# A two-layer gated-attention block: other PSUM banks, a residual and a bias through TensorE, fewer powers, and half of a rounding pass on GpSimd

## What was changed

- **Banks.** bankV is gone and bankD has two banks. `k_kq`, `k_vv` and `k_kk` of a group now use one bank after the other piece's copies are out: bankK, and for groups 1 and 2 (`EARLY`) one of the two bankD, which stage D does not need yet. Stage D uses the pair bankD, but for groups 5 and 7 (`LATE`) the pair bankS, once all groups are through stage A. `d_t4` and `d_up` wait for the last group that used the same pair (`before(g)`).
- **Residual by TensorE.** `b_xnt` makes a second copy of the transposed rows with b2 added (xnTb), and `b_down` adds xnTb through a product with the identity into the same accumulation. `b_tgtb` and `b_y` go; `b_stat2` and `b_u` read bankB, and `b_up` of the next group waits for `u_ready`.
- **Powers.** `d_pow4` and `d_pow5` make the root alone. top and root stand in one tile (tr), and the reciprocal that `scale` does anyway runs over both, so `dequant` takes the inverse root from it.
- **Rounding pass.** `d_t5` becomes `d_t50` on VectorE (first tile) and `d_t51` on GpSimd (second tile).
- **Start.** The first loads are cut smaller and the weights for K come first, `s_center` is split in two, its copies (`s_wqc`, `s_wqc1`) go from VectorE to ScalarE, `s_fill` stands first on GpSimd, and TensorE does six products of a constant tile (`s_warm`) ahead of all.
- **Orders.** All four strings are new.

The core of the diff (the strings cut to their last lines):

```diff
 PE_ORDER = (
...
-    "c_s.6 c_o.6 b_down.7 d_ht0.4 d_ht1.4 d_down.4 d_t4.5 d_up0.5 d_up1.5 c_t.7 c_qq.7 c_s.7 d_ht0.5 d_ht1.5 d_down.5 "
-    "d_t4.6 d_up0.6 c_o.7 d_up1.6 d_ht0.6 d_ht1.6 d_down.6 d_t4.7 d_up0.7 d_up1.7 d_ht0.7 d_ht1.7 d_down.7 ")
...
+    "b_up.7 d_t4.5 c_s.6 d_up0.5 d_up1.5 c_o.6 b_down.7 c_t.7 c_qq.7 d_ht0.4 d_ht1.4 c_s.7 d_down.4 c_o.7 d_t4.6 d_ht0.5 "
+    "d_ht1.5 d_up0.6 d_up1.6 d_down.5 d_t4.7 d_up0.7 d_up1.7 d_ht0.6 d_ht1.6 d_down.6 d_ht0.7 d_ht1.7 d_down.7 ")
...
+LATE = (5, 7)
+EARLY = (1, 2)
...
-        bS, bK, bV = bank("bankS", 2), bank("bankK"), bank("bankV")
-        bB, bC, bD = bank("bankB", 2), bank("bankC"), bank("bankD")
+        bS, bK = bank("bankS", 2), bank("bankK")
+        bB, bC, bD = bank("bankB", 2), bank("bankC"), bank("bankD", 2)
+        def pair(g):
+            return bS if g in LATE else bD
+        def kbank(g):
+            return bD[:, g - 1, :] if g in EARLY else bK[:, 0, :]
...
             def k_vv(g):
...
-                if g:
-                    pe.wait_ge(v1_ready, g)
-                    pe.wait_ge(vbd_ready, g)
+                pe.wait_ge(kbd_ready, g + 1)
+                pe.wait_ge(qT_ready, g + 1)
...
             def k_kk(g):
                 pe.wait_ge(ld_wkk, 16)
-                pe.wait_ge(kbd_ready, g + 1)
-                pe.wait_ge(qT_ready, g + 1)
+                pe.wait_ge(v1_ready, g + 1)
+                pe.wait_ge(vbd_ready, g + 1)
...
             def b_down(g):
...
-                        m = mm(bB[:, 1, tile(t)], hT[g % 2][:, c, tile(t)], w2[:, c, :], start=c == 0, stop=c == FC - 1)
+                        mm(bB[:, 1, tile(t)], hT[g % 2][:, c, tile(t)], w2[:, c, :], start=c == 0, stop=False)
+                    m = mm(bB[:, 1, tile(t)], xnTb[g % 2][:, tile(t)], ident, start=False, stop=True)
...
             def d_t4(g):
                 pe.wait_ge(t4_ready, g + 1)
-                if g:
-                    pe.wait_ge(hqT_ready, T * g)
...
+                if g == LATE[0]:
+                    pe.wait_ge(att_ready, G)
+                elif before(g) is not None:
+                    pe.wait_ge(hqT_ready, T * before(g) + T)
...
-            def b_y(g):
...
-            def d_t5(g):
+            def d_t50(g):
                 dve.wait_ge(qf_ready[1], g + 1)
...
+            def d_t51(g):
+                pool.wait_ge(qf_ready[1], g + 1)
+                behind(pool, t5T_done, g, 2, T)
+                Q.tensor_scalar(t5[g % 2][:, 1, :], z[g % 3][:, 1, 0:F], small["qf1"][g % 2][:, 1:2], RND, ALU.mult, ALU.add).then_inc(t5_ready[1], 1)
...
-                Q.tensor_tensor(small["unroot0"][g % 2][:, :].unsqueeze(2), mv[4][g][:, :, 1:2], mhalf[:, 0:T].unsqueeze(2), ALU.pow).then_inc(unroot_ready[0], 1)
```

More of the change, by code:

```diff
@@ L267, in s_vmean, with s_warm @@
                 pe.wait_ge(vsum_ready, 2)
-                mm(bD[:, 0, 0:2], ones[:, :], vsum[:, :]).then_inc(vmean_ready, 1)
+                pe.wait_ge(wqc_ready, 2)
+                mm(bC[:, 0, 0:2], ones[:, :], vsum[:, :]).then_inc(vmean_ready, 1)
+            def s_warm(_):
+                pe.wait_ge(filled, 1)
+                for _ in range(6):
+                    mm(bD[:, 1, 0:P], ones[:, :], ones[:, :])
             def k_kq(g):
@@ L406, in d_up @@
                 pe.wait_ge(xqT_ready, g + 1)
-                if t == 0:
-                    pe.wait_ge(v1_ready, G)
-                    pe.wait_ge(vbd_ready, G)
-                    if g:
-                        pe.wait_ge(res_ready, T * g)
-                mm((bD if t else bV)[:, 0, :], xqT[g % 2][:, tile(t)], v1q[:, :]).then_inc(up1_done, 1)
+                if not t and before(g) is not None:
+                    pe.wait_ge(res_ready, T * before(g) + T)
+                mm(pair(g)[:, t, :], xqT[g % 2][:, tile(t)], v1q[:, :]).then_inc(up1_done, 1)
             def d_up0(g):
@@ L436, in d_down @@
                     for c in range(FC):
-                        m = mm(bV[:, 0, tile(t)], hqT[g % 2][:, t, c, :], v2q[:, c, :], start=c == 0, stop=c == FC - 1)
+                        m = mm(pair(g)[:, 0, tile(t)], hqT[g % 2][:, t, c, :], v2q[:, c, :], start=c == 0, stop=c == FC - 1)
                 m.then_inc(dn1_done, 1)
@@ L653, in d_z @@
                 dve.wait_ge(ld_rows, 16)
-                behind(dve, t5_ready, g, 3, T)
-                V.scalar_tensor_tensor(z[g % 3][:, t, 0:F], (bD if t else bV)[:, 0, :], small["deq0"][g % 2][:, t:t + 1], row("b1_1"),
+                behind(dve, t5_ready[t], g, 3)
+                V.scalar_tensor_tensor(z[g % 3][:, t, 0:F], pair(g)[:, t, :], small["deq0"][g % 2][:, t:t + 1], row("b1_1"),
                                        ALU.mult, ALU.add).then_inc(z_ready, 1)
@@ L674, in d_deq1 @@
                 dequant(1, g)
-            def d_t5(g):
+            def d_t50(g):
                 dve.wait_ge(qf_ready[1], g + 1)
                 behind(dve, t5T_done, g, 2, T)
-                for t in range(T):
-                    V.tensor_scalar(t5[g % 2][:, t, :], z[g % 3][:, t, 0:F], small["qf1"][g % 2][:, t:t + 1], RND,
-                                    ALU.mult, ALU.add).then_inc(t5_ready, 1)
+                V.tensor_scalar(t5[g % 2][:, 0, :], z[g % 3][:, 0, 0:F], small["qf1"][g % 2][:, 0:1], RND, ALU.mult, ALU.add).then_inc(t5_ready[0], 1)
             def d_res(g):
@@ L689, in d_res @@
                 for t in range(T):
[L690 removed]
+                    V.scalar_tensor_tensor(res[g % 2][:, t, :], pair(g)[:, 0, t * P:(t + 1) * P], small["deq1"][g % 2][:, t:t + 1], x3b[g % 3][:, t, :],
                                            ALU.mult, ALU.add).then_inc(res_ready, 1)
@@ L734, in k_qT @@
                 behind(act, s_done, g, 4)
-                copy(qT[g % 4][:, :], bK[:, 0, GT:2 * GT], qT_ready, scale=HD ** -0.5)
+                copy(qT[g % 4][:, :], kbank(g)[:, GT:2 * GT], qT_ready, scale=HD ** -0.5)
             def k_v(g):
@@ L803, in d_xqt @@
                 behind(act, up1_done, g, 2, T)
-                copy(xqT[g % 2][:, :], bD[:, 0, 0:GT], xqT_ready, bias=-RND)
+                copy(xqT[g % 2][:, :], pair(g)[:, 1, 0:GT], xqT_ready, bias=-RND)
             def d_gelu(g):
@@ L823, in d_ht @@
                 behind(act, dn1_done, g, 2)
-                copy(hqT[g % 2][:, t].rearrange("p c r -> p (c r)"), (bD if t else bV)[:, 0, :], hqT_ready, bias=-RND)
+                copy(hqT[g % 2][:, t].rearrange("p c r -> p (c r)"), pair(g)[:, t, :], hqT_ready, bias=-RND)
             def d_ht0(g):
```

155 lines of the change are left out of this document (83 added, 72 removed), and 96 rows, old and new, of tables (ACT_ORDER, DVE_ORDER, PE_ORDER, POOL_ORDER).

## The program it belongs to

```python
x = x + tanh(g_xattn[0]) * L0_xattn(ctx, layernorm(x))      # stage A: 8 heads of 16, softmax, keys and values from ctx
x = x + tanh(g_ffn[0])   * L0_ffn(layernorm(x))             # stage B
x = x + tanh(g_xattn[1]) * L1_xattn(layernorm(x), ctx, ctx) # stage C: rotated q and k, decay mask, no softmax
x = x + tanh(g_ffn[1])   * L1_ffn(layernorm(x))             # stage D

def L0_ffn(tgt):                       # only expert 0 counts
    x = tgt + relu(tgt @ w1 + b1) @ w2 + b2
    return (x - mean(x)) * rsqrt(var(x) + 1e-5) * gamma + beta

def L1_ffn(x):                         # two bit-linear layers
    h = gelu(bitlinear(x, w1, b1)); return bitlinear(h, w2, b2)

def bitlinear(x, w, b):                # rmsnorm, rows rounded to 8 bits, weights to -1, 0, 1
    scale = 127 / max(|rmsnorm(x)|); q = round(rmsnorm(x) * scale) / scale
    return q @ ternary(w).T + b
```

## The kernel as it stood

| | |
|---|---|
| median of two runs | 165.54 us (164.5 and 166.59) |
| the profiled execution | 166.24 us |
| its span | 164.4 us |
| busy: TensorE products, weight loads | 128.9, 104.4 us |
| busy: VectorE, ScalarE, GpSimd | 131.8, 102.2, 98.3 us |
| mean granted clock of TensorE | 0.941 |
| largest part of the chain that ended last | TensorE 55%, VectorE 16% |

### Its profile

The page is one execution under the profiler, slowest core; times in us unless marked ns, Lnnn a source line. Parts: engine busy times, 40 slices in busy tenths (PEclk is TensorE's granted clock), DMA queues, the critical chain, the costliest instruction groups (busy, mean ns, idle before and its releaser), DMA issues.

```text
span 164.4 us, 3765 instructions
## 1 busy us (share of the span) xinstructions
PE 128.9 (78%) x1149; PEld 104.4 (64%) x1156; DVE 131.8 (80%) x446; ACT 102.2 (62%) x241; POOL 98.3 (60%) x176
## 2 busy tenths in 40 slices
PE   0698989999999999999999999758868745608042
PEld 0376757788798798788878879646847525306041
DVE  0218891489999999999999999999999989585731
ACT  1364767586697477999699689458376361353611
POOL 7557081353366973897375976968877956165030
PEclk9999999999999999999999999999999997765855
DMA  5999200000000000000000000000010000000000
GB/s 135 366 357 422 81 0 0 8 0 2 4 0 0 4 0 2 4 0 2 32 4 0 6 32 0 4 32 0 2 34 6 0 32 0 34 0 0 32 0 32
DMA packets 4195, 6.86 MB, mean 42 GB/s; under 512 B 720, under 2 KB 2768, under 8 KB 4176
## 3 DMA queue, kind: packets, MB, share of 16 engines
q1 hardware_dynamic: 3312, 5.57, 9.3%
q10 hardware_dynamic: 864, 1.05, 2.0%
HBM read 5.58 MB, written 1.05 MB: 40 GB/s over the span
## 4 chain that ended last, share of the span: by engine, by line
PE 55%; DVE 16%; issue 13%; POOL 6%; ACT 4%; DMA 3%; POOLq 1%; DVEq 0%; ACTq 0%
PE bankS L249 13%; PE bankB L249 10%; PE bankK L249 8%; PE bankC L249 7%; PE bankV L249 6%; PE bankS L322 3%; DVE t_amax L667 3%; DMA t_watt<-in_watt 3%; DVE t_t L680 2%; DVE t_stats L449 2%; PE bankV L424 2%; PE bankD L424 2%; PE bankC L256 1%; ACT t_probT L700 1%; PE bankB L256 1%
## 5 line engine op out<-in xcount | busy, mean ns | idle before, releaser
L875 POOL TENSOR_TENSOR t_rstd<-t_mv,t_mhalf 128x2 f32<-128x2 f32 x32 | 23.1, 725 | 12.5 <-DVE t_mv L456 10.1
L449 DVE BATCH_NORM_STATS2 t_stats<-t_x 128x6 f32<-128x128 f32 x64 | 14.9, 276 | 3.8 <-DMA t_x<-in_x 3.2
L700 ACT ACTIVATE t_hqT<-bankV 128x512 bf16<-128x512 f32 x8 | 4.7, 592 | 18.5 <-PE bankV L424 18.5
L249 PE MATMUL bankB<-t_w,t_hT 128*128 128x128 f32 x128 | 15.8, 277 | 0.6 <-ACT t_hT L786 0.6
L424 PE MATMUL bankV<-t_const,t_t 128*128 128x128 f32 x32 | 6.5, 338 | 12.0 <-DVE t_t L680 11.9
L249 PEld LDWEIGHTS bankB<-t_w,t_hT 128*128 128x128 f32 x128 | 15.2, 192 | 1.1 <-ACT t_hT L786 0.8
L249 PE MATMUL bankB<-t_xnT,t_w 128*128 128x256 f32 x64 | 15.3, 382 | 0.0
L249 PE MATMUL bankK<-t_ctx,t_watt 128*128 128x256 f32 x48 | 14.4, 412 | 0.5 <-ACT t_qT L700 0.5
L786 ACT ACTIVATE t_hT<-bankB,t_b 128x256 f32<-128x256 f32 x32 | 13.0, 473 | 2.6 <-PE bankB L249 2.4
L908 POOL TENSOR_TENSOR t_x<-t_att,t_x 128x256 f32<-128x256 f32 x8 | 5.8, 731 | 13.9 <-DVE t_att L540 13.9
L249 PEld LDWEIGHTS bankS<-t_vbd,t_probT 128*64 128x64 f32 x256 | 11.4, 137 | 3.7 <-ACT t_probT L700 2.7
(11 more groups left out here) (110 smaller groups left out, 374.2 us busy)
## 6 DMA issues: line engine op xcount, KB each, us to landing
out<-t_res SPq DMA_DIRECT2D x8, 128.0 KB, 1.7
t_ctx<-in_ctxT SPq DMA_DIRECT2D x1, 640.0 KB, 8.6
t_xT<-in_xT SPq DMA_DIRECT2D x1, 640.0 KB, 9.7
t_x<-in_x SPq DMA_DIRECT2D x1, 640.0 KB, 10.7
...
```

The lines of the kernel that those rows point to most:

```text
L249: return nc.tensor.matmul(out_, lhsT, rhs, start=start, stop=stop)
L449: m = V.bn_stats(stats[:, n, g % 2, t, 0:6], src[:, t, :])
L700: A.activation(dst, src, ACT.Copy, **kw).then_inc(ready, 1)
L875: Q.tensor_tensor(rstd[n][g][:, :].unsqueeze(2), mv[n][g][:, :, 1:2], mhalf[:, 0:T].unsqueeze(2), ALU.pow).then_inc(root_ready[n], 1)
```

## A guess before measuring

VectorE was taken as the bound from 30 to 130 us. To rotation 7: 135.46 - 6.5 + 4.0 - 3.0 = 130.0; plus 4.6 to x3.7 and 17.9 of tail: 152.5 span, with 1.84 154.3, forecast 154 us, range 149 to 162.

## Measured

The kernel now needs 6.0% less time.

The changed kernel takes **156.2 us** (median of 11 runs, 154.71 to 156.47) against 166.36 for the kernel before (10 runs): a ratio of 0.9399, 95% interval 0.9358 to 0.944. I had forecast 154, in a range of 149 to 162.

What follows compares the result with a forecast made beforehand.

Steps and rivals of the forecast that it cites:

- the -6.5: VectorE's net saving up to the end of rotation 7: -3.3 - 2.0 - 2.4 + 1.2 us.
- the first part: Time to the end of group 7's rotation: from 135.46 to 130.0 us.
- TensorE's 4.0: Up to rotation 7's end: 16 added products on TensorE, charged in full at +4.0 us.
- The rival in which TensorE becomes the bound: From 30 to 100 us TensorE cannot be squeezed, so VectorE's 6.5 is lost: 160.8 us in all, chance 0.21.
- the 3.0: At the front: 1.8 us from earlier first scores, 1.2 from warming products and smaller first loads; bounds 0 and 4.
- Rotation 7 to x3.7: Second part, from group 7's rotation to its last-stage input x3: from 9.1 to 4.6 us.
- the tail: Third part, from the end of x3.7 to the end of the span: from 19.8 to 17.9 us.
- The queue that I feared for q1.7 on GpSimd (+1.0): Second part: sum q1.7 stands behind the rounding tiles of groups 4 and 5 on GpSimd, +1.0 us.
- the wait for the one pair of banks: In the tail: transposes of t4 wait because one pair serves both groups; 0.8 us of the 2.6 saved.
- the 2.0: First part: b_u's 16 instructions read their first operand from PSUM, 0.464 to 0.341 each, saving 2.0 us.
- the 4.4 us of that rival: GpSimd's rounding tiles stretch VectorE's SBUF instructions: 4.4 us on VectorE, 0.4 in the tail, 159 in all; chance 0.12.
- The rival that would have made it slower: Late ScalarE copies from the shared K bank stall TensorE, 23 us on top of 154.3: 177 us; chance 0.07.

Runs made afterwards that it cites:

- the last experiment: The changed kernel with the first scores moved behind the first value product in TensorE's queue: 157.06 us, against 156.2 for the changed kernel.

## Review

### Why the prediction was right in its number and only half in its reasons

**The bound.** "From 30 to 130 us VectorE is busy 97.1 of 100: it is the bound" is the step that failed, and with it the -6.5 that came from it in full. The busy share was read rightly, but it does not say who sets the pace. VectorE lost ten us of work in all (131.8 to 121.8), and where 6.5 were to come forward it now idles for 9.3, mostly waiting for TensorE. What came of the first part is 2.9 in the profiled execution; in the run with the powers back, whose 156.3 is that of most executions, rotation 7 ends at 134.40, which is 1.1 better than before and 4.4 later than the 130.0 forecast. Whether VectorE set the pace in the kernel before, no run shows cleanly. Between 60 and 130 us it stood idle there for only 0.9 us, but the chain that ended last was TensorE's for 55% and VectorE's for 16%, which the prediction passed over; up to 98 us that chain lies mostly on TensorE, and from there to rotation 7 mostly on VectorE and GpSimd. In the changed kernel, too, TensorE's hold ends near 100 us: from 100 to 120 it is busy for 16.92 of 20 and VectorE for 18.47, and there the residual put back costs most.

**TensorE's 4.0** was rightly counted. Its size is 3.6 by the starts of the passes (four of them in 0.45 for each group), and the doubled identity charges 3.4 for the same amount again. The rival in which TensorE becomes the bound is what the middle does up to about 100 us. It put the end of rotation 7 at 136.5, 2.1 later than with the powers back and 3.9 later than in the profiled execution.

**The start.** Of the 3.0, 1.8 was for scores that need not wait. They came 3.4 to 3.9 earlier than 12.11, but the last experiment shows what that is worth: less than half of it is passed on. The 1.2 for warming and smaller first loads was not seen: without the passes the time is the same to 0.4, and the loads were not tried by themselves. The half pace that I set beside a listed clock of 1.00 is no contradiction: the trace of the kernel before has no record of the clock ahead of 11.8 us.

**Rotation 7 to x3.7, and the tail.** Forecast 4.6 and 17.9, measured 3.54 and 16.91. The queue that I feared for q1.7 on GpSimd (+1.0) cost about nothing: 3.54 is the path of 3.6 that I had added up. In the tail I put 0.8 on the wait for the one pair of banks. That wait is where the loop shows in one group; the loop itself set the distance of the last four results. Opening it is worth 5.9 us by the changed kernel without group 7's pair, and 8.1 by the kernel before with the pair and the new order of its end. Of the latter 4.7 (in the profiled execution) lie ahead of x3.7, where I had counted the order alone. I had taken the wait for one of the tail's smaller ones because I looked at one turn of it. So the two sums came near, but part of what they counted as order and small waits hung on the pair. That the profiled span came within 0.5 us of the forecast is in part luck: the first part fell short by 2.6, and the other two made up 2.1 of it.

**Small terms.** b_u takes 343 ns in the median and 351 at most, as forecast; that this is due to PSUM is only part of it, since b_u out of SBUF took 376 in the kernel with the residual put back, not the 464 of before. So that swap accounts for 0.5 of the 2.0. Single lines of the changed kernel (count; least, median, most in ns; compare):

```profile
L604 DVE SCALAR_TENSOR_TENSOR t_u<-bankB,t_mv,t_ggamma x16: 307/343/351, 29.7 to 127.4; 128x128 f32<-128x128 f32 x16
L711 DVE TENSOR_SCALAR t_t<-t_z,t_qf x8: 445/483/836, 60.5 to 146.6; 128x512 f32<-128x512 f32 x8
L973 POOL TENSOR_SCALAR t_t<-t_z,t_qf x8: 692/697/988, 60.6 to 146.7; 128x512 f32<-128x512 f32 x8
L486 DVE BATCH_NORM_STATS2 t_stats<-t_x x64: 250/278/295, 6.7 to 136.3; 128x6 f32<-128x128 f32 x64
L486 DVE BATCH_NORM_STATS2 t_stats<-bankB x16: 255/282/299, 28.8 to 126.2; 128x6 f32<-128x128 f32 x16
```

bn_stats out of PSUM costs what I took, nothing (282 against 278). The rounding tile on GpSimd takes 0.70, and 0.92 to 0.99 in the three that start within 0.1 us behind VectorE's tile (at 60.60 and in the two at the very end), under the 1.1 I took. Where GpSimd's tile starts first, by 0.13 and 0.19 us, VectorE's takes 0.84 and 0.79 in place of 0.48. With both tiles on GpSimd all sixteen take 0.69 to 0.70. This fits the two engines holding each other up, by 0.2 to 0.4 us in five of the eight groups; the 4.4 us of that rival did not come. The Trainium skill, GPSIMD Engine Reference, Engine selection, advises VectorE for elementwise work, though it puts operations with one input, as this one is, at about line rate on GpSimd too; measured, the tile takes 0.697 there and 0.483 on VectorE. By that advice the move is a loss; in the kernel before, alone, it was one (+4.6); in the changed kernel it gains 0.9. The fewer powers brought nothing that shows.

**The K bank.** The rival that would have made it slower did not come: among the listed waits of TensorE in the changed kernel none is for copies ahead of bankK. The order leaves enough other products in between. TensorE's largest wait before and its three largest after tell the rest (columns as in the waits above). Before:

```profile
PE bankV L424 <- DVE t_t L680: 11.9, 4, 5.3
```

After:

```profile
PE bankC L277 <- issue: 2.7, 1, 2.7
PE bankS L277 <- POOL t_t L967: 2.4, 1, 2.4
PE bankD L461 <- DVE t_t L711: 2.4, 1, 2.4
```

Of the 11.9 us that TensorE waited for rounded tiles of the second quantiser (t_t on VectorE), 11.5 lie in the loop's last three turns, in front of the results of groups 5, 6 and 7. They have become 2.4.

What the runs leave open: which limit stands beneath TensorE in the middle, how the 8.1 us divide into the pair and the order, and how the 4.6 of GpSimd's tile in the kernel before divide.
